# A graph attention layer with its last two pipeline stages one step earlier, smaller rings and another PSUM layout

## What was changed

In the second layer `shifted` follows `maxima` in the same iteration of VectorE instead of one later, and with it `summed` on TensorE and `sums` on VectorE come one iteration earlier (s-2 and s-3). The loops are one iteration shorter. VectorE makes the one-hots one step ahead, after picking the scores, instead of two, and the rings of one-hots shrink from 7, 5 and 3 to 5, 3 and 2. TensorE's wait for `ev` ahead of the scores is gone: the wait for `oht`, whose one-hots VectorE now makes after the scores before have been read, covers it. ScalarE's loop names the weights ahead of the scored one-hots. In PSUM the iota row shares a bank with pE, and the spread maxima have one buffer in a bank of their own instead of two in the banks of the sums.

```diff
--- before.py
+++ after.py
@@ -1226,7 +1226,7 @@
 
 def phase_layer1(nc, A):
 
-    QO, QT, QV = 7, 5, 4
+    QO, QT, QV = 5, 3, 4
     with ExitStack() as ctx:
         sem = lambda n: ctx.enter_context(nc.semaphore(n))
         sb = lambda n, s, d: ctx.enter_context(nc.sbuf_tensor(n, s, d))
@@ -1240,7 +1240,7 @@
         OHx = sb("ohx", [P, 2, O, P], F32)
         idx, typ, cont = A.idx1, A.typ1, A.cont1
         trow, xrow = A.trow, A.xrow
-        TY = sb("ty", [P, 3, O, R], BF16)
+        TY = sb("ty", [P, 2, O, R], BF16)
         pr = sb("prod", [P, O, 3 * R], F32)
         ev = sb("ev", [P, QV, O], F32)
         ms = sb("mslot", [P, O], F32)
@@ -1254,11 +1254,11 @@
         ex = sb("ex", [P, 2, O], F32)
         pX = ctx.enter_context(nc.psum_tensor("p1_x", [P, O, P], F32))
 
-        pE = pb("p1_e", [P, O, 3 * R])
-        iota = pb("p1_iota", [P, P])
-        p_s = [[ctx.enter_context(nc.psum_tensor(f"p1_s{i}{h}", [P, 512], F32)) for h in range(2)] for i in range(2)]
-        pS = [[t[:, 0:4 * (D + 1)].rearrange("p (j c) -> p j c", c=D + 1) for t in pair] for pair in p_s]
-        pB = [pair[1][:, 512 - 3 * O:512].rearrange("p (j c) -> p j c", c=3) for pair in p_s]
+        p_ei = ctx.enter_context(nc.psum_tensor("p1_ei", [P, 512], F32))
+        pE = p_ei[:, 0:O * 3 * R].rearrange("p (j c) -> p j c", c=3 * R)
+        iota = p_ei[:, 512 - P:512]
+        pB = pb("p1_b", [P, O, 3])
+        pS = [[pb(f"p1_s{i}{h}", [P, 4, D + 1]) for h in range(2)] for i in range(2)]
         names = "oht e ev ohe x m3 b ed ohx s0 s acc dve act ex ty landed".split()
         S = {n: sem("l1_" + n) for n in names}
         s_g = [sem(f"l1_g{q}") for q in range(4)]
@@ -1294,10 +1294,10 @@
                 ins.then_inc(S["ohe"], 1)
 
             for s in range(SO + 2):
+                if s >= 2:
+                    weights(s - 2)
                 if s < SO:
                     scored(s)
-                if s >= 2:
-                    weights(s - 2)
 
         @block.tensor
         def _(e):
@@ -1311,8 +1311,6 @@
                 e.reg_load(treg, trow[0:1, s, :])
                 e.reg_load(xreg, xrow[0:1, s, 0:1])
                 e.wait_ge(S["oht"], s + 1)
-                if s:
-                    e.wait_ge(S["ev"], s)
                 for j in range(O):
                     b = e.snap(breg[j], min_val=0, max_val=NB)
                     e.matmul(pE[:, j, :], OHT[:, s % QT, j, :], A.S23[:, bass.ds(b, 1), :], start=True, stop=False)
@@ -1332,7 +1330,7 @@
             def spread(s):
                 e.wait_ge(S["m3"], s + 1)
                 for j in range(O):
-                    last = e.matmul(pB[s % 2][:, j, :], OHT[:, s % QT, j, :], m3[:, s % 2, j, :], start=True, stop=True)
+                    last = e.matmul(pB[:, j, :], OHT[:, s % QT, j, :], m3[:, s % 2, j, :], start=True, stop=True)
                 last.then_inc(S["b"], 1)
 
             def summed(s, h):
@@ -1345,17 +1343,17 @@
                 last.then_inc(S["s" if h else "s0"], 1)
 
             scores(0)
-            for s in range(SO + 3):
+            for s in range(SO + 2):
                 if 1 <= s <= SO:
                     turned(s - 1)
                 if s + 1 < SO:
                     scores(s + 1)
-                if s >= 3:
-                    summed(s - 3, 0)
+                if s >= 2:
+                    summed(s - 2, 0)
                 if 1 <= s <= SO:
                     spread(s - 1)
-                if s >= 3:
-                    summed(s - 3, 1)
+                if s >= 2:
+                    summed(s - 2, 1)
 
         @block.vector
         def _(e):
@@ -1376,7 +1374,7 @@
             def onehots(s):
                 e.tensor_tensor(out=OH[:, s % QO, :, :], in0=iota.unsqueeze(1).to_broadcast([P, O, P]),
                                 in1=A.dstl[:, s * O:(s + 1) * O].unsqueeze(2).to_broadcast([P, O, P]), op=ALU.is_equal)
-                e.tensor_tensor(out=TY[:, s % 3, :, :], in0=iota[:, 0:R].unsqueeze(1).to_broadcast([P, O, R]),
+                e.tensor_tensor(out=TY[:, s % 2, :, :], in0=iota[:, 0:R].unsqueeze(1).to_broadcast([P, O, R]),
                                 in1=typ[:, s * O:(s + 1) * O].unsqueeze(2).to_broadcast([P, O, R]), op=ALU.is_equal)
                 e.wait_ge(s_dr[s // G % 2], 16 * (s // G // 2 + 1))
                 e.tensor_scalar(out=OHT[:, s % QT, :, :], in0=drow[:, s // G % 2, s % G, :, :], scalar1=A.kcol[:, 0:1], scalar2=None,
@@ -1387,7 +1385,7 @@
                 e.wait_ge(S["oht"], s + 1)
                 step(e.tensor_tensor(out=pr[:, :, :].rearrange("p s (a r) -> p s a r", r=R),
                                      in0=pE.rearrange("p s (a r) -> p s a r", r=R),
-                                     in1=TY[:, s % 3, :, :].unsqueeze(2).to_broadcast([P, O, 3, R]), op=ALU.mult))
+                                     in1=TY[:, s % 2, :, :].unsqueeze(2).to_broadcast([P, O, 3, R]), op=ALU.mult))
                 stepped()
                 e.tensor_reduce(out=ev[:, s % QV, :], in_=pr[:, :, :], axis=AXX, op=ALU.add).then_inc(S["ev"], 1)
 
@@ -1435,22 +1433,21 @@
 
             def shifted(s):
                 e.wait_ge(S["b"], s + 1)
-                step(e.tensor_reduce(out=md[:, :], in_=pB[s % 2], axis=AXX, op=ALU.add))
+                step(e.tensor_reduce(out=md[:, :], in_=pB[:, :, :], axis=AXX, op=ALU.add))
                 stepped()
                 e.scalar_tensor_tensor(out=ed[:, s % 2, :], in0=ev[:, s % QV, :], scalar=0.0, in1=md[:, :],
                                        op0=ALU.max, op1=ALU.subtract).then_inc(S["ed"], 1)
 
             e.wait_ge(s_io, 1)
             onehots(0)
-            onehots(1)
-            for s in range(SO + 4):
+            for s in range(SO + 3):
                 if s < SO:
                     scores(s)
-                if s + 2 < SO:
-                    onehots(s + 2)
-                weave(*([maxima(s - 1)] if 1 <= s <= SO else []), *([sums(s - 4)] if s >= 4 else []))
-                if 2 <= s < SO + 2:
-                    shifted(s - 2)
+                if s + 1 < SO:
+                    onehots(s + 1)
+                weave(*([maxima(s - 1)] if 1 <= s <= SO else []), *([sums(s - 3)] if s >= 3 else []))
+                if 1 <= s <= SO:
+                    shifted(s - 1)
 
 
 def phase_out(nc, A):
```

## The program it belongs to

```python
def _L1_gnn_ref(h, fc_weight, attn_weight, src, dst, etype):
    Z = jnp.einsum('ni,rio->nro', h, fc_weight)          # 8 relations
    z_s = Z[src, etype]
    z_d = Z[dst, etype]
    aw = attn_weight[etype, :, 0]
    e = jax.nn.relu(jnp.sum(jnp.concatenate([z_s, z_d], axis=1) * aw, axis=1))
    m = jax.ops.segment_max(e, dst, num_segments=N)
    ex = jnp.exp(e - m[dst])
    denom = jax.ops.segment_sum(ex, dst, num_segments=N)
    alpha = ex / denom[dst]
    return jax.ops.segment_sum(alpha[:, None] * z_s, dst, num_segments=N)

x = _layernorm(x + _L1_gnn_ref(x, fc_weight, attn_weight, src, dst, edge_type_8), axis=-1)
```

## Where the time went without the edit

| | |
|---|---|
| time, median of 3 runs | 5584.99 us (5584.41 to 5585.71) |
| the profiled execution: its own time | 5585.71 us |
| its span | 5584.0 us |
| busy share: TensorE, its weight loads, VectorE, ScalarE, GpSimd | 55%, 50%, 53%, 23%, 54% |
| granted TensorE clock, mean | 0.519 |

### Its profile

The page is one execution under the profiler, slowest core; times in us unless marked ns, Lnnn a source line. Parts: engine busy times, 40 slices in busy tenths (PEclk is TensorE's granted clock), DMA queues, the critical chain, the costliest instruction groups (busy, mean ns, idle before and its releaser), DMA issues. The chain is left out here.

```text
span 5584.0 us, 71029 instructions
## 1 busy us (share of the span) xinstructions
PE 3080.6 (55%) x17849; PEld 2768.8 (50%) x17849; DVE 2980.1 (53%) x9486; ACT 1278.0 (23%) x4180; POOL 3034.1 (54%) x3265
## 2 busy tenths in 40 slices
PE   2265555455555555545784066555555656655576
PEld 1264444444444444444772055555555555555565
DVE  1265554455555555555773065555555555555567
ACT  0100000000000000000022044444444444444455
POOL 5525555555555555555215706666666666666631
PEclk5555555555555555555566555555555555555555
DMA  3211111111111111111125101111111111111111
GB/s 115 82 45 51 46 53 53 45 51 46 54 52 45 52 46 53 52 44 52 53 100 181 28 27 46 47 47 47 47 47 47 47 47 47 47 47 47 47 38 32
DMA packets 172540, 300.15 MB, mean 54 GB/s; under 512 B 71719, under 2 KB 78235, under 8 KB 158844
## 3 DMA queue, kind: packets, MB, share of 16 engines
q0 software_dynamic: 100032, 105.03, 9.8%
q1 hardware_dynamic: 70662, 188.25, 9.4%
q10 hardware_dynamic: 1462, 2.30, 0.1%
HBM read 260.36 MB, written 34.99 MB: 53 GB/s over the span
## 5 line engine op out<-in xcount | busy, mean ns | idle before, releaser
L453 POOL DMA_INDIRECT ring<-Btab,idx x1563 | 1486.5, 951 | 1214.7 <-DVE XA L846 610.3
L453 POOL DMA_INDIRECT ring<-Ztab,idx x1563 | 1479.9, 947 | 922.2 <-issue 400.0
L719 PE MATMUL p_m<-A,oht 128*128 x1664 | 438.3, 365 | 1061.8 <-DVE full L853 1023.5
L1344 PE MATMUL p_s<-ring,ohx 128*128 x3328 | 808.9, 420 | 191.2 <-issue 187.2
L732 PE MATMUL p_s<-msg,oh 128*128 128x64 f32 x3328 | 763.8, 418 | 178.2 <-issue 137.0
L1344 PEld LDWEIGHTS p_s<-ring,ohx 128*128 128x128 f32 x3328 | 738.8, 325 | 214.4 <-issue 214.1
L732 PEld LDWEIGHTS p_s<-msg,oh 128*128 128x128 f32 x3328 | 731.0, 329 | 204.8 <-issue 204.5
L873 DVE TENSOR_REDUCE p_t<-p_m 128x256 f32<-128x768 f32 x416 | 380.0, 958 | 817.4 <-remote 809.6
L719 PEld LDWEIGHTS p_m<-A,oht 128*128 128x128 bf16 x1664 | 237.6, 145 | 1153.8 <-issue 1109.8
L1402 DVE TENSOR_REDUCE mslot<-p_x 128x8 f32<-128x1024 f32 x208 | 254.7, 1225 | 896.8 <-remote 882.6
L632 ACT ACTIVATE msg<-p_t 128x512 f32<-128x512 f32 x208 | 124.2, 597 | 2552.7 <-issue 2161.9
(11 more groups left out here) (211 smaller groups left out, 2716.4 us busy)
## 6 DMA issues: line engine op xcount, KB each, us to landing
drow<-drow_d SPq DMA_DIRECT2D x104, 1024.0 KB
eaT<-in_eaT_in SPq DMA_DIRECT2D x208, 128.0 KB
Ztab<-Z_stage SPq DMA_DIRECT2D x49, 536.0 KB, 5.1
ring<-Btab,idx POOLq DMA_INDIRECT x1563
ring<-Ztab,idx POOLq DMA_INDIRECT x1563
xTB<-in_xTB_in SPq DMA_DIRECT2D x7, 448.0 KB, 4.0
Btab<-B_stage SPq DMA_DIRECT2D x7, 448.0 KB, 6.0
ring<-in_xTA_in SPq DMA_DIRECT2D x7, 448.0 KB, 4.2
```

What stands on the lines that cost most here:

```text
L453: e.indirect_dma_start(out=ring[:, place(t), :], out_offset=None, in_=table[:, :], in_offset=bass.IndirectOffsetOnAxis(ap=idx[:, t:t + 1], ...
L719: e.matmul(parts(j), OHT[:, s % 2, j, :], A.A3[:, bass.ds(b, 1), :].rearrange("p a c -> p (a c)"), start=True, stop=True)
L1344: last = e.matmul(pS[s % 2][h][:, j % 4, :], OHx[:, s % 2, j, :], ring[:, bass.ds(t, 1), 0:D + 1], start=True, stop=True)
```

## Measured

Slower: a run takes 0.57% more time than it did.

| | before | changed |
|---|---|---|
| time, median | 5584.7 us (5584.1 to 5585.7) | 5616.3 us (5615.1 to 5618.7) |
| ratio | | 1.0057, 95% interval 1.0039 to 1.0075 |
| profiled execution, span | 5584.0 us | 5663.3 us |
| first gather of the second layer | 2997.5 us | 3024.6 us |
| long wait of GpSimd for ring space | 126.5 us | 134.9 us |

The changed kernel is slower by 31.6 us. Its profiled execution was some 49 us longer than its timed ones (5665.0 against 5616.3 us), and 27.1 us of the difference to the profile before lie ahead of the second layer's first gather, in code that the change does not touch.

A forecast was written before the change was run, and what follows sets the result against it. The prediction took the second layer's slow pace to hang on the gathers, in one loop where GpSimd waits for ring space from TensorE's sums. 0 x 170 + 1 x 7.5 us, perhaps half kept, gave 5585 - 6 = 5579 us, range 5545 to 5592.

The forecast's parts named there:

- the one-hots' room: Second layer, VectorE: one-hots wanted in the same iteration still end before the transposes at both paces, so no cost.
- each new wait: Second layer: `ed` ends over 6 us ahead of the next sums half, and one-hots end before the transposes.
- The pace with gathers stays: Second layer while GpSimd gathers: each iteration frees the same 8 tiles, so 11.84 us stays over some 170 iterations.
- One iteration of fill and drain goes: Second layer's loops and GpSimd's long wait: one iteration of about 7.5 us saved, perhaps half kept: 4 to 7.5 us.
- The strongest way to the other side: Some 40 fast iterations, VectorE's new waits: 0.4 us more each, 16 us less 6 gained, 5595 us; slower had 0.15.

The follow-up runs named there:

- common edit: Against the kernel before: constant waits for gathered tiles instead of a register count, second layer's TensorE loads ring places in two halves; 5612.6 us.
- the two later groups: Follow-up kernels: four on one chip, from 5612.6 to 5638.9 us; two with the scores reading fixed rows on another, 5595.2 and 5601.6 us.

## Review

### Why the prediction was wrong, point by point

**The main cause.** TensorE's scores take their addresses from registers, and its sequencer computes them, 16 register instructions a step, in order with its waits. (A one-hot tile is the operand that picks a slot's rows; the sequencer is the part of an engine that reads its instructions, runs the register instructions itself and hands out the rest.) Before, the one-hots of a step were ready an iteration early, so this work ran ahead under the transposes; with the one-hots made only one step ahead it begins when they are done. Behind the last gather the scores' matmuls then took 1.86 us to go out instead of 1.09, and the iteration 8.28 us instead of 7.52. On one chip, and with one small edit common to both, the changed kernel took 5638.9 us and the kernel before 5612.6 us, 26.3 us less. With the scores' register work left out of both (the scores then read fixed rows, so these kernels leave out the choice of rows), the difference was 6.3 us and the pace equal, 7.34 and 7.35 us. The records of the sequencer (line, operation, count, ns min/median/max, first and last start) are from the changed kernel, behind its last gather:

```profile
L1315 PEldq FUSED_REGOPS  x120: 53/53/53, 5480.8 to 5599.0; - x120
...
L1319 PEldq FUSED_REGOPS  x120: 67/68/68, 5481.0 to 5599.1; - x120
...
L1338 PEldq TENSOR_LOAD <-tabs x15: 767/769/781, 5483.1 to 5599.3; - x15
```

In one step of the changed kernel the semaphore of the one-hots came at 5522.16 us, the first register instruction ran at 5522.19, the sixteenth at 5524.45, one every 0.15 us, and the load of the sums' places (0.77 us) began at 5524.60. The transposes ahead of these scores end at 5522.93 by their row: the register work began 0.74 us ahead of that. In the kernel before it began 1.48 us ahead (at 5452.38, with the transposes' row ending at 5453.86), and the same load began at 5454.76. Counted from the transposes' end the load begins 1.67 us behind now and 0.90 us before, 0.77 us later. The order is the same in every step behind the last gather but the final two: in the changed kernel the first register instruction starts 0.04 us behind the end of the one-hots, in the kernel before some 6 us behind it and at once behind the register loads (0.16 to 0.26 us). TensorE's granted clock does not explain it: it is 0.50, the lower level of 1.2 GHz, around both of these steps, and eight transposes take 1.91 us in both. Over longer stretches behind the last gather it was 0.55 before (5400 to 5500 us) and 0.51 changed (5480 to 5600 us), but stretches of 20 us with up to 0.59 are also found in the changed kernel with fixed rows, at 7.34 us an iteration, and in the kernel with only the one-hots late, at 8.03 us.

**The step that failed: the one-hots' room.** The prediction held that the one-hots, made an iteration early before and now wanted in the iteration that makes them, have room because they "end before the transposes do at both paces". That was true and beside the point. It measured the room against when the scores' matmuls can run, not against when their issue begins. The one-hots end at 5522.15 us, 0.8 us ahead of the transposes' end, and there they delay register work that before ran 1.48 us ahead of it. The prediction looked at no sequencer instruction, and these aren't counted as busy.

**The loop.** The prediction looked at each new wait by itself and found room at both. They close a loop of one iteration, here as measured in one step behind the last gather: from the end of the one-hots 2.45 us to the load of the sums' places, 0.93 us to the first half of the sums, 1.55 us to the weights of the spread maxima, 0.62 us until VectorE sees these, 2.73 us of VectorE (subtraction, picking of scores, one-hots), 8.28 us together, the measured pace. But the subtraction's new place is the smaller part: with only the one-hots late, and the subtraction where it was, the kernel took 5632.2 us, 19.7 more than the kernel before with the same common edit, in iterations of 7.38 and 8.62 us in turn; and the changed kernel with the one-hots two steps ahead again (with the larger rings, the wait for the picked scores and the iota row in SBUF) took 5622.4 us, 16.5 less than with them late.

**The pace with gathers stays.** The prediction had an iteration stay at 11.84 us while gathers are under way. Right. On one chip it was 11.93 us before and 11.94 changed. The first two profiles differ by 0.14 us an iteration (11.81 and 11.95), but on the other chip the kernel before, with the edit common to both, had 11.93 as well, and the profiled execution of the changed kernel was 49 us above its timed ones. So I do not count them to the change; 172 iterations of 0.14 us would have made 24 us.

**One iteration of fill and drain goes, 4 to 7.5 us.** Only partly, and this term was sized wrong: on one chip no net gain is seen. From the last maxima to the end it went from 55.4 to 50.9 us, 4.5 us. The iteration saved in GpSimd's long wait comes back: with one-hots two ahead and the stages early, that wait was 4.7 us shorter and the stretch behind the last gather 5.3 us longer; with the register work left out of both kernels, the way to the end of the wait was 2.0 us shorter and the stretch behind the last gather 5.5 us longer. Gathers that start an iteration sooner end an iteration sooner, and the slow pace between is the same.

**The strongest way to the other side** was that the two new waits, for the spread maxima and for the one-hots, cost 0.4 us in each of some 40 fast iterations, 16 us, less 6 gained: 5595 us. The place was right, the sizes were not, and no mechanism was given for the 0.4 us. On one chip it is 0.71 us (8.08 against 7.37 on the mean) in the 32 iterations without gathers, those in GpSimd's long wait included: 23 us of the 26.3, with next to no gain to set against it; in the timed pair the whole came to 31.6 us. The range ended at 5592 us because this way was priced too low and judged unlikely, without a look at what TensorE's sequencer does behind the wait.

**How far it is settled.** That the register work behind the late one-hots is the cause is shown by its removal. That removal also took the scores' register loads away, but these stand ahead of the wait for the one-hots: in the changed kernel they were done 0.98 us or more before the first register instruction in every step behind the last gather, so it is the computations that are late. The PSUM layout and the smaller rings cost no pace, as the pair with fixed rows shows; the new order on ScalarE was not tried alone, but was in that pair too. The 6.3 us left in that pair were not taken apart by a further edit. The 31.6 us of the timed pair and the 26.3 us of the pair with the common edit are of different chips and differ by that edit; their 5 us are left open.

The Trainium skill, Perfetto Trace Analysis, Per-engine timelines, tells that a matmul is pushed into a wait queue, where it waits for its semaphores while the sequencer goes on to the next instruction, and that a sequencer-only instruction waits in the sequencer itself. The trace agrees: in the kernel before the register work of the scores runs while transposes are still going out, and in the changed one its first instruction runs 0.03 us behind the semaphore and nothing of it before.

### What to carry to other kernels

Where a matmul's address comes from a register, count the register instructions behind each wait of TensorE, at what they measure (here 0.15 us each, and 0.6 to 0.8 us for a load of eight registers): data must be ready that much earlier than the matmul. Before shortening a ring of prepared operands, ask which sequencer runs ahead on it, not only which engine has slack. And a stage moved one iteration forward need not gain if it shortens no pace: what it saved here at the start of the slow stretch it paid at the end.

### What the runs showed of the hardware

**TensorE's completions lag while gathers are under way.** In the kernel before, the eight matmuls of the first half of the sums were issued by 4018.52 us and their semaphore came at 4024.17; the scores' matmuls left 1.4 us apart; the spread maxima, issued by 4019.81, came at 4027.83, and the second half of the sums and the transposes at 4027.92 and 4028.01, all together, after the last gather in flight had landed at 4027.30. Without gathers the transposes, issued by 5453.44, came at 5453.87. In the stretch where GpSimd issues gathers without a pause, VectorE stood up to 42 us for one step's transposes.

```profile
4023.49 0.18 PE L1318 MATMUL p_e<-S,oht 128*128 x1
...
4024.89 0.18 PE L1323 MATMUL p_e<-ring,ident_h 128*128 x1 [1.22 <-issue]
...
4026.31 0.18 PE L1318 MATMUL p_e<-S,oht 128*128 x1 [1.24 <-issue]
```

So a step with gathers has seven distances of about 1.25 us from the start of one gather to the next and one of about 3 us (3.04 us in the kernel before, on the mean of 172), in which GpSimd waits for ring space until the completions come. An iteration then took 11.93 to 11.97 us in all four kernels that ran on one chip, early or late one-hots, early or late sums. What holds the completions back was not tried. The Trainium skill, Perfetto Trace Analysis, Tensor Engine Instruction, says that the profiler's end of a matmul is a model; the trace agrees, with transposes that end at 4023.49 us by their rows and are waited for until 4028.01.

**Register loads.** The Trainium skill, Runtime: NRT & Kernel Launch, Instruction fetch mechanics, puts a register load (TENSOR_LOAD) at about 200 ns per register even in bulk; there it is the runtime's own load, from HBM. Here, from SBUF, a load of four registers took 0.33 us (in the kernels with the common edit), one of eight 0.60 or 0.77 us and one of a single register 0.48 us. That is 0.07 to 0.10 us per register in loads of four and eight, and the measurement decides for loads from SBUF.

```profile
L1310 PEldq TENSOR_LOAD <-tabs x208: 590/596/772, 2996.9 to 5510.6; - x104
...
L1312 PEldq TENSOR_LOAD <-tabs x208: 477/484/500, 2998.2 to 5511.9; - x104
```

The first row is the load of eight, the second that of one, in the kernel before (line, operation, count, ns min/median/max, first and last start).

**A gather beside a vector instruction.** With the iota row in SBUF instead of PSUM, the gather that overlaps VectorE's one-hot instruction (two inputs from SBUF) took 1.42 us in most steps instead of 0.95; with the row in PSUM none took over 1.2 us.

**Chips.** The kernel before took 5584.7 us in the timed pair, and 5627.8 and 5621.9 us on the chips of the two later groups: these differences are larger than the whole effect.
